# Two expert products on TensorE: half-width stationary operands in the main tiles, and transposes four tiles ahead

## What was changed

In main tiles the stationary operand is now 64 columns (slots) wide instead of 128: each expert's half of the slots is multiplied by that expert's matrix only, and the two halves write the upper and the lower 64 partitions of the same PSUM columns. In the first product the two halves alternate within each of the two pieces of the contraction. ScalarE evicts such a tile with one activation of 128 partitions instead of two of 64. Spill tiles are computed as before. `AHEAD` goes from 2 to 4: TensorE transposes the four tiles of the next group and then multiplies the four of this one. For that the transposed tiles have a second set of buffers (`m_odd`), taken in turn by the group's number.

```diff
-AHEAD = 2
+AHEAD = 4
...
         m_xT = [m[:, 0:2 * P].rearrange("p (c s) -> p c s", c=2) for m in m_flat]
+        m_odd = sb("m_odd", [P, GROUP, 2, P])
+        m_turned = [m_xT, [m_odd[:, t] for t in range(GROUP)]]
...
 # ScalarE, first product (the second has the same with m_y and D)
-                    for h in range(2):
-                        rows = slice(h * HALVED, (h + 1) * HALVED)
-                        last = nc.scalar.activation(m_yh[rows, d, t, :], bank[2 + t][rows, h * R:(h + 1) * R], ACT.Copy)
+                    if first_order(g)[n] < PART_MAIN:
+                        last = nc.scalar.activation(m_yh[:, d, t, :], bank[2 + t][:, 0:R], ACT.Copy)
+                    else:
+                        for h in range(2):
+                            rows = slice(h * HALVED, (h + 1) * HALVED)
+                            last = nc.scalar.activation(m_yh[rows, d, t, :], bank[2 + t][rows, h * R:(h + 1) * R], ACT.Copy)
...
 # TensorE, first product
-                n = R * (2 // len(pair))
-                for h, matrix in enumerate(pair):
-                    into = bank[2 + t][:, h * n:(h + 1) * n]
+                if halves:
                     for c in range(2):
-                        last = nc.tensor.matmul(into, m_xT[t][0:HALF, c, :], matrix[:, ..., c * R:(c + 1) * R], start=(c == 0), stop=(c == 1))
+                        for h, matrix in enumerate(pair):
+                            own_rows = slice(h * HALVED, (h + 1) * HALVED)
+                            last = nc.tensor.matmul(bank[2 + t][own_rows, 0:R], m_turned[j % 2][t][0:HALF, c, own_rows],
+                                                    matrix[:, c * R:(c + 1) * R], start=(c == 0), stop=(c == 1))
+                else:
+                    for h, matrix in enumerate(pair):
+                        into = bank[2 + t][:, h * R:(h + 1) * R]
+                        for c in range(2):
+                            last = nc.tensor.matmul(into, m_turned[j % 2][t][0:HALF, c, :], matrix[:, c * R:(c + 1) * R], start=(c == 0), stop=(c == 1))
...
-                        pairs = [[f_all[0:HALF, e:e + 2, :]] for e in at]
+                        pairs = [[f_all[0:HALF, e + h, :] for h in range(2)] for e in at]
...
 # TensorE, second product
-                n = D * (2 // len(pair))
                 for h, matrix in enumerate(pair):
-                    last = nc.tensor.matmul(bank[2 + t][:, h * n:(h + 1) * n], m_xT[t][:, 0, :], matrix, start=True, stop=True)
+                    own_rows = slice(h * HALVED, (h + 1) * HALVED)
+                    if halves:
+                        last = nc.tensor.matmul(bank[2 + t][own_rows, 0:D], m_turned[j % 2][t][:, 0, own_rows], matrix, start=True, stop=True)
+                    else:
+                        last = nc.tensor.matmul(bank[2 + t][:, h * D:(h + 1) * D], m_turned[j % 2][t][:, 0, :], matrix, start=True, stop=True)
...
-                        pairs = [[r_all[:, e:e + 2, :].rearrange("p e d -> p (e d)")] for e in at]
+                        pairs = [[r_all[:, e + h, :] for h in range(2)] for e in at]
...
 # VectorE, first product (the second has the same with m_mm1)
-                    if j >= 1:
-                        dve.wait_ge(sem["m_mm0"], (j - 1) * GROUP + t + 1)
-                    nc.vector.tensor_copy(m_xT[t][0:HALF], turn_bank[t][0:HALF, 0:2 * P].rearrange("p (c s) -> p c s", c=2)).then_inc(sem["m_xt0"], 1)
+                    if j >= 2:
+                        dve.wait_ge(sem["m_mm0"], (j - 2) * GROUP + t + 1)
+                    nc.vector.tensor_copy(m_turned[j % 2][t][0:HALF], turn_bank[t][0:HALF, 0:2 * P].rearrange("p (c s) -> p c s", c=2)).then_inc(sem["m_xt0"], 1)
```

More of the change, by code:

```diff
@@ L923, in keep_second @@
                     act.wait_ge(sem["m_mm1"], j * GROUP + t + 1)
-                    for h in range(2):
-                        rows = slice(h * HALVED, (h + 1) * HALVED)
-                        last = nc.scalar.activation(m_y[rows, d, t, :], bank[2 + t][rows, h * D:(h + 1) * D], ACT.Copy)
+                    if j - FIRST_GROUP[g] < PART_MAIN:
+                        last = nc.scalar.activation(m_y[:, d, t, :], bank[2 + t][:, 0:D], ACT.Copy)
+                    else:
+                        for h in range(2):
+                            rows = slice(h * HALVED, (h + 1) * HALVED)
+                            last = nc.scalar.activation(m_y[rows, d, t, :], bank[2 + t][rows, h * D:(h + 1) * D], ACT.Copy)
                     last.then_inc(sem["m_done1"], 1)
@@ L1187, in turn_first, with multiply_first @@
                 last.then_inc(sem["m_turn0"], 1)
-            def multiply_first(j, t, pair):
+            def multiply_first(j, t, pair, halves):
                 pe.wait_ge(sem["m_xt0"], j * GROUP + t + 1)
@@ L1193, in multiply_first, with first_product @@
                     pe.wait_ge(sem["m_done0"], (j - 1) * GROUP + t + 1)
-                n = R * (2 // len(pair))
-                for h, matrix in enumerate(pair):
-                    into = bank[2 + t][:, h * n:(h + 1) * n]
+                if halves:
                     for c in range(2):
-                        last = nc.tensor.matmul(into, m_xT[t][0:HALF, c, :], matrix[:, ..., c * R:(c + 1) * R], start=(c == 0), stop=(c == 1))
+                        for h, matrix in enumerate(pair):
[7 more added lines that the diff above has]
+                            last = nc.tensor.matmul(into, m_turned[j % 2][t][0:HALF, c, :], matrix[:, c * R:(c + 1) * R], start=(c == 0), stop=(c == 1))
                 last.then_inc(sem["m_mm0"], 1)
-            def first_product(g, n, pairs):
+            def first_product(g, n, pairs, halves):
                 j = FIRST_GROUP[g] + n
@@ L1209, in first_product @@
                     for now in range(t, t + AHEAD):
-                        multiply_first(j, now, pairs[now])
+                        multiply_first(j, now, pairs[now], halves)
             pe.wait_ge(sem["tiles_known"], 1)
@@ L1225, in _ @@
                         pairs = [[f_all[0:HALF, bass.ds(e[2 * t + h], 1), :].squeeze(1) for h in range(2)] for t in range(GROUP)]
-                    first_product(g, n, pairs)
+                    first_product(g, n, pairs, jj < PART_MAIN)
             def turn_second(j, t):
@@ L1234, in turn_second, with multiply_second @@
                 nc.tensor.transpose(turn_bank[t][:, 0:P], m_h[:, d, t, :], ident[:]).then_inc(sem["m_turn1"], 1)
-            def multiply_second(j, t, pair):
+            def multiply_second(j, t, pair, halves):
                 pe.wait_ge(sem["m_xt1"], j * GROUP + t + 1)
@@ L1240, in multiply_second, with second_product @@
                     pe.wait_ge(sem["m_done1"], (j - 1) * GROUP + t + 1)
-                n = D * (2 // len(pair))
                 for h, matrix in enumerate(pair):
-                    last = nc.tensor.matmul(bank[2 + t][:, h * n:(h + 1) * n], m_xT[t][:, 0, :], matrix, start=True, stop=True)
+                    own_rows = slice(h * HALVED, (h + 1) * HALVED)
+                    if halves:
+                        last = nc.tensor.matmul(bank[2 + t][own_rows, 0:D], m_turned[j % 2][t][:, 0, own_rows], matrix, start=True, stop=True)
+                    else:
+                        last = nc.tensor.matmul(bank[2 + t][:, h * D:(h + 1) * D], m_turned[j % 2][t][:, 0, :], matrix, start=True, stop=True)
                 last.then_inc(sem["m_mm1"], 1)
-            def second_product(g, j, pairs):
+            def second_product(g, j, pairs, halves):
                 stop = FIRST_GROUP[g] + PART_GROUPS[g]
@@ L1254, in second_product @@
                     for now in range(t, t + AHEAD):
-                        multiply_second(j, now, pairs[now])
+                        multiply_second(j, now, pairs[now], halves)
             pe.wait_ge(sem["m_done0"], GROUPS * GROUP)
@@ L1268, in _ @@
                         pairs = [[r_all[:, bass.ds(e[2 * t + h], 1), :].squeeze(1) for h in range(2)] for t in range(GROUP)]
-                    second_product(g, FIRST_GROUP[g] + jj, pairs)
+                    second_product(g, FIRST_GROUP[g] + jj, pairs, jj < PART_MAIN)
         @block.vector
@@ L1609, in turned_second @@
                     dve.wait_ge(sem["m_turn1"], j * GROUP + t + 1)
-                    if j >= 1:
-                        dve.wait_ge(sem["m_mm1"], (j - 1) * GROUP + t + 1)
-                    nc.vector.tensor_copy(m_xT[t][:, 0], turn_bank[t][:, 0:P]).then_inc(sem["m_xt1"], 1)
+                    if j >= 2:
+                        dve.wait_ge(sem["m_mm1"], (j - 2) * GROUP + t + 1)
+                    nc.vector.tensor_copy(m_turned[j % 2][t][:, 0], turn_bank[t][:, 0:P]).then_inc(sem["m_xt1"], 1)
             sums = [None, Steps(dve, "sum_steps1", K4 - 1), Steps(dve, "sum_steps2", K4)]
```

## The computation

```python
# f_know: (128, 192, 128), r_know: (128, 128, 192), K = 4
logits_fk = einsum('bsd,nd->bsn', x @ W_fk + b_fk, emb_fk_n)
logits_rk = einsum('bsd,nd->bsn', x @ W_rk + b_rk, emb_rk_n)
w_fk = topk_sparsify(softmax(logits_fk), K)     # four weights per token, the rest 0
w_rk = topk_sparsify(softmax(logits_rk), K)
all_h = einsum('bsd,ndr->bsnr', x, f_know)      # first product
h = einsum('bsnr,bsn->bsr', all_h, w_fk)
all_out = einsum('bsr,nrd->bsnd', h, r_know)    # second product
out = einsum('bsnd,bsn->bsd', all_out, w_rk)
```

## Where the time went without the edit

| | |
|---|---|
| median of 3 runs | 1007.41 us (1004.4 to 1008.71) |
| span of the profiled execution | 1005.3 us |
| TensorE busy (matmuls) | 842.1 us, 84% |
| VectorE, GpSimd, ScalarE busy | 691.8, 552.8, 431.6 us |
| chain that ended last | PE 31%, DVE 28%, POOL 17%, issue 13% |
| line L1198, matmuls of the first product, in the chain | 17% of the span |
| first product, second product | from 560 to 779 us, from 786 to 953 us |
| evictions L906 (first), L926 (second) | 106.3 us, 127.1 us |

### Its profile

One profiled execution on the slowest core, in us unless ns is written; L12 is line 12 of the kernel. 1 busy time (PEld: TensorE's weight loads), 2 busy tenths in 40 slices (PEclk: granted clock), 3 DMA queues, 4 the chain that ended last, 5 costly groups with the idle time before them and its releaser, 6 DMA issues.

```text
span 1005.3 us, 21117 instructions
## 1 busy us (share of the span) xinstructions
PE 842.1 (84%) x5575; PEld 692.3 (69%) x5575; DVE 691.8 (69%) x4357; ACT 431.6 (43%) x1339; POOL 552.8 (55%) x764
## 2 busy tenths in 40 slices
PE   5789999999999999977731799999999799699900
PEld 3778888888888777754420688999988458565800
DVE  2199999999999899947694599874444244255423
ACT  0134334434444344425430254444544488578800
POOL 5256556665666565525477471007773677673065
PEclk9689989989999599967555799999999799899955
DMA  9233443443433265201732876557898677588533
GB/s 319 96 136 125 171 170 136 148 145 140 169 115 118 103 205 184 89 21 34 183 104 75 260 244 174 140 154 204 283 408 335 210 261 254 191 276 283 191 106 90
DMA packets 81580, 177.17 MB, mean 176 GB/s; under 512 B 12952, under 2 KB 38232, under 8 KB 78648
## 3 DMA queue, kind: packets, MB, share of 16 engines
q1 hardware_dynamic: 56088, 120.62, 37.2%
q10 hardware_dynamic: 14112, 32.12, 8.3%
q0 software_dynamic: 11264, 23.09, 7.7%
HBM read 94.25 MB, written 81.53 MB: 175 GB/s over the span
## 4 chain that ended last, share of the span: by engine, by line
PE 31%; DVE 28%; POOL 17%; issue 13%; ACT 6%; DMA 3%; SPq 1%; ACTq 1%; POOLq 0%; DVEq 0%
PE bank L1198 17%; DVE work L1335 12%; DVE top L1329 9%; ACT m_y L926 5%; POOL early L742 5%; PE bank L1186 4%; POOL slots_g L749 3%; POOL slots_x L720 3%; PE bank L1243 2%; PE bank L954 1%; PE bank L974 1%; POOL eqbd L622 1%; PE bank L999 1%; DMA early<-in_vocab,ids 1%; POOL sc L672 1%
## 5 line engine op out<-in xcount | busy, mean ns | idle before, releaser
L1335 DVE MATCH_REPLACE8 work<-top,work 128x68 f32<-128x68 f32 x896 | 179.2, 211 | 0.1
L906 ACT ACTIVATE m_y<-bank 64x128 f32<-64x128 f32 x392 | 106.3, 271 | 144.9 <-PE bank L1198 142.6
L926 ACT ACTIVATE m_y<-bank 64x192 f32<-64x192 f32 x392 | 127.1, 324 | 49.7 <-PE bank L1243 27.0
L1198 PE MATMUL bank<-f_all,place 96*128 (+1 forms) x792 | 146.3, 329 | 0.0
L1329 DVE MAX8 top<-work 128x8 f32<-128x68 f32 x896 | 128.9, 213 | 6.5 <-ACT tru L792 6.2
L1198 PEld LDWEIGHTS bank<-f_all,place 96*128 96x128 f32 x792 | 117.4, 193 | 7.4 <-issue 0.2
L1243 PE MATMUL bank<-r_all,place 128*128 (+1 forms) x396 | 118.2, 423 | 0.2 <-ACT m_y L926 0.2
L742 POOL DMA_INDIRECT early<-slots_h,s_all x68 | 65.6, 964 | 89.2 <-DMA slots_h<-m_y 68.8
L1604 DVE COPY place<-bank 96x256 f32<-96x256 f32 x147 | 57.4, 417 | 81.5 <-PE bank L1186 77.1
L1612 DVE COPY place<-bank 128x128 f32<-128x128 f32 x147 | 38.0, 287 | 100.8 <-PE bank L1234 100.6
L954 PE MATMUL bank<-early,xp 128*128 128x192 f32 x432 | 94.2, 382 | 6.7 <-DMA xp<-in_a_x 5.2
(11 more groups left out here) (187 smaller groups left out, 1692.9 us busy)
## 6 DMA issues: line engine op xcount, KB each, us to landing
early<-slots_x SPq DMA_DIRECT2D x49, 384.0 KB, 3.9
slots_y<-m_y ACTq DMA_DIRECT2D x49, 384.0 KB, 3.2
slots_h<-m_y ACTq DMA_DIRECT2D x49, 256.0 KB, 4.4
early<-slots_g SPq DMA_DIRECT2D x49, 256.0 KB, 3.3
f_all<-in_f_know SPq DMA_DIRECT2D x16, 768.0 KB, 9.3
r_all<-in_r_know SPq DMA_DIRECT2D x16, 768.0 KB
slots_x<-zero SPq DMA_DIRECT2D x28, 360.0 KB, 3.0
slots_x<-zero SPq DMA_DIRECT2D x28, 336.0 KB, 3.3
```

The costliest lines, as they stand in the source:

```text
L906: last = nc.scalar.activation(m_yh[rows, d, t, :], bank[2 + t][rows, h * R:(h + 1) * R], ACT.Copy)
L926: last = nc.scalar.activation(m_y[rows, d, t, :], bank[2 + t][rows, h * D:(h + 1) * D], ACT.Copy)
L1198: last = nc.tensor.matmul(into, m_xT[t][0:HALF, c, :], matrix[:, ..., c * R:(c + 1) * R], start=(c == 0), stop=(c == 1))
L1335: last = nc.vector.match_replace(work[:, par, c, :], top8[:, c, :], work[:, par, c, :], TAKEN)
```

## Timing with the edit

Faster: a run takes 3.3% less time than it did.

| | before | after |
|---|---|---|
| median | 1008.06 us (4 runs, 1004.4 to 1011.28) | 975.44 us (4 runs, 974.1 to 977.14) |
| ratio | | 0.9668 (95% interval 0.9638 to 0.9698) |
| span of the profiled execution | 1005.3 us | 974.6 us |
| TensorE matmuls busy | 842.1 us | 771.8 us |
| ScalarE busy | 431.6 us | 354.1 us |

A forecast was written before the change was run, and what follows sets the result against it. The prediction took TensorE to pace the first product's main tiles, with DMA transfers and GpSimd's gathers limiting what arrives. Savings of 15 + 5 + 3 + 5 = 28 us from 1007.4 us gave 979 us, between 964 and 1007.

The forecast's parts named there:

- The step that nothing before could show: Main tiles: two matmuls with outputs in different halves of the PSUM partitions run side by side; expected, seen in no row before.
- the main products at half: First product's main tiles: matmuls take half, 0.87 us less per pair, 1.73 us per group, 28 us over a part's 16 main groups.
- The size of the gain in the first product's first part: First product, part 0: transfers alone need 55 of 72 us, so at most 17 us gained; 15 taken.
- the bound: First product, part 1, main groups: DMA share 0.92 over 70 us allows at most 5.6 us; 5 taken.
- 3 + 5 us: Second product: 3 us from GpSimd's chain losing waits on VectorE's sums, 5 us from the last part.
- the floor of the last part: Second product's last part: DMA share 0.87 over 39 us allows at most 5 us; 5 taken.
- The sum of 28 us: Whole kernel: 15 + 5 + 3 + 5 us saved of 1007.4 us.
- its case against itself: Half-width matmuls run one after another, each change drains perhaps 0.1 us, 32 main groups lose some 6 us: 1013 us; slower 0.11.

## Review

### Why the time came out near the prediction, and which of its terms were wrong

**The main cause** of the 32.6 us is that in main tiles two matmuls with 64-column stationary operands, whose results go to different halves of the PSUM partitions, run side by side. 32 records of 128 moving columns take 1.90 us where 32 of the same columns at full width take 3.57 us, and a main group of the first product 1.90 us where it took 3.46 us. With the same narrow operands but both results in the same 64 partitions they took 3.64 us, and the kernel 1016.38 us instead of 975.44. In the second product the gain also needs what this layout allows, one eviction per tile instead of two: with two put back the kernel took 993.79 us, so that some 18 of the 32.6 us were gone. The Trainium skill, "TensorEngine Tiling (Array Packing)", section "Overview", gives up to 2x for a dimension of at most 64; the trace agrees, with 3.46 / 1.90 = 1.8.

**The step that nothing before could show was right.** The prediction saw that the moving columns set the cost and that the change streams as many of them, so that all hung on the two matmuls running side by side, and it expected that they would. It put the main products at half; they took 1.90 us of 3.46, 1.56 us less per group and not 1.73.

**The size of the gain in the first product's first part was wrong: 15 us predicted, 5.1 measured.** The prediction took the transfers for the next limit there, since the DMA engines were 0.77 busy. The next limit was VectorE: one group needs its four copies of turned tiles and one search for slots, which run one after the other in 4.17 us, and TensorE's period had been 4.34 us. So only 0.17 us per main group, 2.7 us, could be gained. Another 1.3 us came at the start, where the second group's products began 7.0 us after the first transpose instead of 8.3, and 0.9 us in the spill groups. The profile of before had VectorE busy 64 of 72 us in that stretch, some 3.9 us of each 4.34, and the prediction did not sum that up per group. With 17 of VectorE's 25 searches moved out of this part, main groups without a search ran at 2.95 us, those with one at 4.17 us, the part took 98.0 us instead of 107.5, and the kernel 967.13 us.

**In the first product's second part the reason held and the bound did not: 5 us predicted and at most 5.6 thought possible, 7.0 measured.** While the second matrices load, the DMA engines are busy all the time (share 1.00 at 389 GB/s, before 0.92 at 352), and TensorE waits 10.9 us for rows. The floor of 64.4 us, worked out as 0.92 of 70 us, was too high: the main groups took 60 us. Two things were not in it. The rate rose more than the share did, so the share did not tell how much the transfers could still take. And the floor assumed the same bytes during these groups: about 24.6 MB moved then before (352 GB/s over 70 us) and 23.3 MB after (389 GB/s over 60 us), the rest outside them.

**The second product's gain was put far too low: 3 + 5 us predicted, 7.9 + 13.6 measured.** The prediction again used a DMA share, 0.87 over 39 us, as the floor of the last part. The 39 us were only 13 of its 16 main groups, and the bytes then went through faster (340 GB/s against 278), so that the main groups took 38 us instead of 51. It also set aside the evictions, as it looked at the first product, where ScalarE waits for TensorE. In the second product a main group cost TensorE 3.02 us and ScalarE 3.17 us, so both had to get shorter: one activation of 128 partitions and 192 columns takes 331 ns, and two of 64 partitions 324 ns each. With two evictions per tile put back, the second product took 162.6 us instead of 146.3 (164.7 us with the new order alone), and the kernel 993.79 us. The Trainium skill, "TensorEngine Tiling (Array Packing)", section "Performance Considerations", says that tiling speeds up TensorE but not the copies out of PSUM, which may become the bottleneck after a 4x speedup; the trace agrees, and here they took 3.17 us per group against TensorE's 3.02 already before the speedup. With half width and single evictions in the second product alone the kernel took 985.25 us (0.9737 of the kernel before, against 0.9668), so this product brings more of the gain than the first.

The 7.9 us in the second product's first part are of the kind that the prediction named, waits of GpSimd's scatters for VectorE's sums, which go at the pace of TensorE's groups: 8.2 us of them before in that stretch and 0.3 us after, as the waits of GpSimd show, before and then after:

```profile
POOL slots_g L749 <- DVE early L1632: 8.2, 2, 4.4
```

```profile
POOL slots_g L751 <- DVE early L1649: 0.3, 1, 0.3
```

They were 8 us and not 3. GpSimd then issues one transfer per 1.28 us with hardly a pause to the end of the stretch and TensorE waits 14.5 us for it, so a faster product gains nothing more there.

**The new order, transposes four tiles ahead with a second set of buffers, had a gain of its own that the prediction did not count.** Alone it made the kernel 0.84% faster (1000.65 us), with a first product as long as before: it shortened the gap between the products from 7.8 to 4.5 us and the second product by 3 us. In the changed kernel the gap is 7.6 us again, and the order pays in another way: with transposes two tiles ahead that kernel took 987.46 us, as TensorE then goes twice as often between transposes and half-width products.

**The total was near by luck, because the errors cancelled.** The sum of 28 us held 20 for the first product and 8 for the second; measured were 12 and 21.5. The total says little on the terms, and the stretches show which of them held.

### What to carry to other kernels

If a tile's rows belong to two matrices, give each matrix its half of the stationary columns and the results their own half of the PSUM partitions: the columns stream side by side, and one eviction takes both. Before the gain is summed, work out for each stage what every other engine needs per group, in a row and with its waits, since the next limit can be 4% below the present one. A DMA share below 1 is a hint and no floor, since the rate can rise more than the share and bytes can move into the stages beside; two main stages here beat the floor taken from it.

### What the runs showed of the hardware

Going between full-width transposes and half-width products has a price. With transposes two tiles ahead a group goes there and back twice instead of once, and takes 3.28 us against 2.95 us in the first product and 2.34 us against 2.04 us in the second, with TensorE busy throughout: some 0.3 us for going there and back, or 0.15 us per change. Full-width products pay nothing for it: their group takes 4.34 us with transposes two tiles ahead (2 x 2.17) and, with the new order alone, 0.88 + 3.46 = 4.34 us with four. Part of the price is seen in the transposes, eight records of which take 0.88 us beside full-width products and 1.05 us beside half-width ones; the rest lies in the products. So an estimate from these numbers is that the 1.90 us of a main group's products hold some 0.15 us of it, and that without it the products would take 1.75 us, half of the 3.46 us of full width. The prediction had put a change at perhaps 0.1 us, in its case against itself. The Trainium skill, "TensorEngine Tiling (Array Packing)", section "Key Properties", says that a change of the tiling mode drains TensorE; the trace agrees, with some 0.15 us per change. Products with narrow operands that share their 64 partitions pay it and gain nothing (3.64 us per group against 3.46).
